# First group in halves through attention and both norms; shared products behind its logits; powers on POOL

**Profiler page.** The page is one execution under the profiler, slowest core; times in us unless marked ns, Lnnn a source line. Parts: engine busy times, 40 slices in busy tenths (PEclk is TensorE's granted clock), DMA queues, the critical chain, the costliest instruction groups (busy, mean ns, idle before and its releaser), DMA issues.

```text
span 265.5 us, 5949 instructions
## 1 busy us (share of the span) xinstructions
PE 237.4 (89%) x1678; PEld 205.4 (77%) x1678; DVE 118.1 (44%) x532; ACT 129.2 (49%) x294; POOL 162.3 (61%) x213
## 2 busy tenths in 40 slices
PE   8989989497999899988398579999999999999984
PEld 4746767366776678977287569999999999999953
DVE  3689957547484158429603033322211222237513
ACT  1586376047426534533054154655656555556650
POOL 4667878786873762457665756667555445546640
PEclk9999999898899999999979999999999999999999
DMA  5995211112645412444355445546775777689954
GB/s 164 318 428 197 61 58 47 53 48 60 190 105 141 153 37 61 127 141 130 100 150 151 119 142 152 164 140 184 210 218 161 236 207 234 201 250 358 310 188 156
DMA packets 30175, 43.45 MB, mean 164 GB/s; under 512 B 5200, under 2 KB 16208, under 8 KB 29888
## 3 DMA queue, kind: packets, MB, share of 16 engines
q1 hardware_dynamic: 25248, 33.13, 41.5%
q0 software_dynamic: 4320, 9.41, 10.2%
q10 hardware_dynamic: 576, 0.53, 0.6%
HBM read 30.44 MB, written 12.62 MB: 162 GB/s over the span
## 4 chain that ended last, share of the span: by engine, by line
PE 73%; DVE 7%; another core or an unknown queue 6%; ACT 6%; issue 6%; POOL 0%; ACTq 0%; DVEq 0%
PE bank L1111 23%; PE bank L1088 21%; PE bank L1008 8%; PE bank L1000 7%; PE bank L968 3%; PE bank L1062 3%; PE bank L1015 2%; PE bank L952 2%; ACT n L556 2%; DVE stats L653 2%; PE bank L942 2%; PE bank L1150 1%; PE bank L959 1%; ACT q L546 1%
## 5 line engine op out<-in xcount | busy, mean ns | idle before, releaser
L516 POOL DMA_INDIRECT y_rows<-y,dest x71 | 70.3, 991 | 59.2 <-ACT y L621 50.0
L1111 PE MATMUL bank<-w,hT 128*128 x568 | 75.6, 277 | 8.9 <-issue 5.4
L1111 PEld LDWEIGHTS bank<-w,hT 128*128 128x128 f32 x568 | 71.4, 193 | 12.8 <-issue 11.3
L489 POOL DMA_INDIRECT expert_rows<-n,slot x64 | 62.8, 981 | 26.2 <-issue 17.2
L1088 PE MATMUL bank<-xT,w_ring 128*128 128x128 f32 (+1 forms) x432 | 75.0, 311 | 3.2 <-ACT hT L615 3.2
L1088 PEld LDWEIGHTS bank<-xT,w_ring 128*128 128x128 f32 x432 | 59.8, 193 | 5.3 <-issue 3.4
L615 ACT ACTIVATE hT<-bank 128x512 f32<-128x512 f32 x71 | 42.3, 596 | 34.8 <-PE bank L1088 18.3
L883 DVE COPY xT<-bank 128x512 f32<-128x512 f32 (+2 forms) x19 | 12.5, 656 | 94.4 <-PE bank L1062 53.1
L621 ACT ACTIVATE y<-bank,gate 128x128 f32<-128x128 f32 x71 | 26.1, 367 | 39.8 <-PE bank L1111 19.9
L1008 PEld LDWEIGHTS bank<-sw,sT 128*128 128x128 f32 x224 | 30.5, 202 | 10.4 <-issue 10.1
L1008 PE MATMUL bank<-sw,sT 128*128 128x128 f32 x224 | 31.6, 287 | 0.2 <-issue 0.2
(11 more groups left out here) (145 smaller groups left out, 221.6 us busy)
## 6 DMA issues: line engine op xcount, KB each, us to landing
w_ring<-in_w1T SPq DMA_DIRECT2D x54, 256.0 KB
x_ring<-expert_rows SPq DMA_DIRECT2D x71, 72.5 KB
w<-in_w2T SPq DMA_DIRECT2D x2, 1024.0 KB, 12.0
kT<-y_rows SPq DMA_DIRECT2D x8, 256.0 KB
out<-xres SPq DMA_DIRECT2D x8, 256.0 KB
nT<-y_rows SPq DMA_DIRECT2D x7, 256.0 KB, 2.8
xres<-in_xP SPq DMA_DIRECT2D x3, 512.0 KB, 6.7
kT<-in_ctxT SPq DMA_DIRECT2D x3, 512.0 KB, 7.1
```

The costliest lines, as they stand in the source:

```text
L489: pool.indirect_dma_start(out=x_dram[:, :], out_offset=bass.IndirectOffsetOnAxis(ap=slot[:, i, k:k + 1], axis=0), in_=n[:, i, :], in_offse ...
L516: pool.indirect_dma_start(out=y_dram[:, :], out_offset=bass.IndirectOffsetOnAxis(ap=dest[:, b:b + 1], axis=0), in_=y[:, j], in_offset=None ...
L1111: last = pe.matmul(ps_y(b), hidden(b, c), w2[:, ds(at + c * D, D)], start=(c == 0), stop=(c == HC - 1))
```

**Old kernel.**

| | before |
|---|---|
| median of 3 runs | 266.88 us |
| lowest, highest | 264.99, 267.55 us |
| the profiled execution, its own time | 267.25 us |
| its span | 265.5 us |
| mean granted clock of TensorE | 0.981 |
| PE busy | 237.4 us (89%), 1678 matmuls |
| DVE busy | 118.1 us (44%), 532 instructions |
| ACT busy | 129.2 us (49%), 294 instructions |
| POOL busy | 162.3 us (61%), 213 instructions |

**Task.**

```python
def attn(Q, K):                      # per sequence of 64 rows
    scores = tril(K @ K.T)           # causal mask by product, no softmax
    return Q + scores @ Q

def ffn(x, ...):
    shared = silu(x @ shared_w1.T) @ shared_w2.T
    top, idx = top_k(x @ gate_w.T, 2); gates = softmax(top)
    expert_out = silu(x @ experts_w1.T) @ experts_w2.T     # per expert
    return shared + sum of the two chosen experts' outputs times their gates

x = x + tanh(g_xattn) * attn(layernorm(x), ctx)
x = x + tanh(g_ffn) * ffn(layernorm(x), ...)
```

**Change tried.** Group 0 goes through first norm, application of the scores, residual and second norm in two halves of two tiles; the second half's product goes to another PSUM bank (`ps_so[1]`). On POOL the second norm of group 0 still stands behind the routing constants; the first norms of groups 1 and 2 come behind it. POOL makes the powers of groups 3 to 5 (first norm) and 2 and 3 (second norm) between the scatters of group 0, and the Newton run of step 1 is gone. The pauses between the scatters of groups 0 to 3 are gone, and the block constants stand behind the scatters of group 0. On ScalarE the gates' tanh comes first, and the q of groups 1 and 2 behind the evacuation of nT of group 0. On TensorE ten of the 28 warming matmuls are gone; the shared products begin right behind the logits of group 0. In the expert stage a wait for all residuals counts one more.

The diff, cut to its core:

```diff
+    POWERS1, POWERS2 = 6, 4
...
+        def tiles_of(g, half):
+            return range(G) if half is None else range(half * G // 2, (half + 1) * G // 2)
+        def ps_attn(half):
+            return ps_so[1] if half == 1 else ps_q
+        def count_of(g, half=None):
+            return half + 1 if half is not None else g + 2 if g >= 0 else 0
...
-            def norm(slot_kind, done):
+            def norm(slot_kind, tiles, done):
                 slot, kind = slot_kind
-                chained(pool.tensor_tensor(rstd[:, slot, kind], var_eps[:, slot, kind], minus_half[:, :], ALU.pow))
-                pool.tensor_tensor(shift[:, slot, kind], neg_mean[:, slot, kind], rstd[:, slot, kind], ALU.mult).then_inc(done, 1)
-            def norm1(g):
-                pool.wait_ge(stats1_done, g + 1)
-                norm(first(g), shift1_done)
-            def norm2(g):
-                pool.wait_ge(stats2_done, g + 1)
-                norm(second(g), shift2_done)
+                t = slice(tiles[0], tiles[-1] + 1)
+                chained(pool.tensor_tensor(rstd[:, slot, kind, t], var_eps[:, slot, kind, t], minus_half[:, t], ALU.pow))
+                pool.tensor_tensor(shift[:, slot, kind, t], neg_mean[:, slot, kind, t], rstd[:, slot, kind, t], ALU.mult)\
+                    .then_inc(done, 1)
+            def norm1(g, half=None):
+                pool.wait_ge(stats1_done, count_of(g, half))
+                norm(first(g), tiles_of(g, half), shift1_done)
+            def norm2(g, half=None):
+                pool.wait_ge(stats2_done, count_of(g, half))
+                norm(second(g), tiles_of(g, half), shift2_done)
...
-            norm1(0)
+            norm1(0, 0)
+            norm1(0, 1)
+            routing_constants()
+            norm2(0, 0)
+            norm2(0, 1)
             norm1(1)
-            routing_constants()
-            norm2(0)
             norm1(2)
             norm2(1)
-            norm1(3)
-            block_constants()
             for g in range(GROUPS):
                 pool.wait_ge(slots_done, g + 1)
                 for i, (t, k) in enumerate([(t, k) for t in range(G) for k in range(K if g < GB else 1)]):
                     scatter_x(g, t, k)
-                    if i % 2 == 1 and g < GROUPS - 1:
+                    if (g, i) == (0, 0):
+                        norm2(2)
+                        norm1(3)
+                    if (g, i) == (0, 2):
+                        norm1(4)
+                    if (g, i) == (0, 4):
+                        norm2(3)
+                        norm1(5)
+                    if i % 2 == 1 and GB <= g < GROUPS - 1:
                         pause()
+                if g == 0:
+                    block_constants()
...
             def centre_and_scale(g):
                 slot, kind = first(g)
-                if g < GROUPS // 2:
-                    act.wait_ge(shift1_done, g + 1)
-                else:
-                    act.wait_ge(pairs_done, g // 2 - 1)
-                at_least(act, attn_psum, g - 1)
-                for t in range(G):
-                    act.activation(q[:, g % 2, t * D:(t + 1) * D], xres[:, tile(g, t)], ACT.Identity,
-                                   bias=shift[:, slot, kind, t:t + 1], scale=rstd[:, slot, kind, t:t + 1]).then_inc(q_done, 1)
+                if g >= POWERS1:
+                    act.wait_ge(pairs_done, 1)
+                at_least(act, attn_psum, count_of(g - 2))
+                for half in (0, 1) if g == 0 else (None,):
+                    if g < POWERS1:
+                        act.wait_ge(shift1_done, count_of(g, half))
+                    for t in tiles_of(g, half):
+                        act.activation(q[:, g % 2, t * D:(t + 1) * D], xres[:, tile(g, t)], ACT.Identity,
+                                       bias=shift[:, slot, kind, t:t + 1], scale=rstd[:, slot, kind, t:t + 1]).then_inc(q_done, 1)
             def normalise(g):
                 slot, kind = second(g)
-                if g < 2:
-                    act.wait_ge(shift2_done, g + 1)
-                else:
-                    act.wait_ge(pairs_done, g // 2)
-                for t in range(G):
-                    act.activation(n[:, g * G + t, 0:D], xres[:, tile(g, t)], ACT.Identity,
-                                   bias=shift[:, slot, kind, t:t + 1], scale=rstd[:, slot, kind, t:t + 1]).then_inc(n_done, 1)
+                if g >= POWERS2:
+                    act.wait_ge(pairs_done, g // 2 - 1)
+                for half in (0, 1) if g == 0 else (None,):
+                    if g < POWERS2:
+                        act.wait_ge(shift2_done, count_of(g, half))
+                    for t in tiles_of(g, half):
+                        act.activation(n[:, g * G + t, 0:D], xres[:, tile(g, t)], ACT.Identity,
+                                       bias=shift[:, slot, kind, t:t + 1], scale=rstd[:, slot, kind, t:t + 1]).then_inc(n_done, 1)
...
-            centre_and_scale(0)
             act.wait_ge(g_in, 16)
             act.activation(tanh_g[:, :], tanh_g[:, :], ACT.Tanh).then_inc(tanh_done, 1)
             act.wait_ge(tanh_done, 1)
             act.activation(half_g[:, :], tanh_g[:, 1:2], ACT.Copy, scale=0.5).then_inc(tanh_done, 1)
             act.wait_ge(tanh_done, 2)
-            centre_and_scale(1)
+            centre_and_scale(0)
             normalise(0)
-            centre_and_scale(2)
             for s in range(GROUPS):
                 evacuate_nT(s)
                 some = units_of(s)
-                if s % 2 == 0:
-                    if s == 0:
-                        normalise(1)
+                if s == 0:
+                    centre_and_scale(1)
+                    after_units(some[:4])
+                    centre_and_scale(2)
+                    after_units(some[4:])
+                    normalise(1)
+                elif s == 1:
+                    after_units(some[:2])
+                    centre_and_scale(3)
+                    after_units(some[2:4])
+                    normalise(2)
+                    after_units(some[4:])
+                    centre_and_scale(4)
+                elif s == 2:
+                    after_units(some[:4])
+                    normalise(3)
+                    centre_and_scale(5)
+                    after_units(some[4:])
+                elif s % 2 == 0:
                     if in_range(s + 3):
                         centre_and_scale(s + 3)
                     after_units(some[:4])
-                    if s > 0 and in_range(s + 1):
+                    if in_range(s + 1):
                         normalise(s + 1)
+                    after_units(some[4:])
                 else:
                     after_units(some[:4])
                     if in_range(s + 1):
                         normalise(s + 1)
                     if in_range(s + 3):
                         centre_and_scale(s + 3)
-                after_units(some[4:])
+                    after_units(some[4:])
...
-            def mean_variance(g, slot_kind, which, part_done):
+            def raw_statistics(g, half, which, part_done):
+                for t in tiles_of(g, half):
+                    dve.bn_stats(stats[:, which, g % 2, t, :], xres[:, tile(g, t)]).then_inc(part_done, 1)
+            def aggregate(g, half, slot_kind, which, part_done):
                 slot, kind = slot_kind
-                for t in range(G):
-                    dve.bn_stats(stats[:, which, g % 2, t, :], xres[:, tile(g, t)]).then_inc(part_done, 1)
-                dve.wait_ge(part_done, G * (2 * g + 1))
-                for t in range(G):
+                tiles = tiles_of(g, half)
+                earlier = 2 * (G * g + tiles[0])
+                dve.wait_ge(part_done, earlier + len(tiles))
+                for t in tiles:
                     dve.bn_aggr(mv[:, slot, kind, t, :], stats[:, which, g % 2, t, :]).then_inc(part_done, 1)
-                dve.wait_ge(part_done, G * (2 * g + 2))
-            def for_power(slot_kind):
+                dve.wait_ge(part_done, earlier + 2 * len(tiles))
+            def for_power(g, half, slot_kind):
                 slot, kind = slot_kind
-                dve.tensor_scalar(neg_mean[:, slot, kind], mv[:, slot, kind, :, 0], -1.0, None, ALU.mult)
-                return dve.tensor_scalar(var_eps[:, slot, kind], mv[:, slot, kind, :, 1], EPS, None, ALU.add)
-            def statistics1(g):
+                tiles = tiles_of(g, half)
+                t = slice(tiles[0], tiles[-1] + 1)
+                dve.tensor_scalar(neg_mean[:, slot, kind, t], mv[:, slot, kind, t, 0], -1.0, None, ALU.mult)
+                return dve.tensor_scalar(var_eps[:, slot, kind, t], mv[:, slot, kind, t, 1], EPS, None, ALU.add)
+            def raw_statistics1(g, half=None):
                 dve.wait_ge(x_in[load_of[g]], 16)
-                mean_variance(g, first(g), 0, stats1_part)
+                raw_statistics(g, half, 0, stats1_part)
+            def end_statistics1(g, half=None):
```

(108 more changed lines are left out.)

**Effect.** Slower: a run takes 3.8% more time than it did.

The changed kernel takes 278.13 us (median of 10 runs) against 267.74 us of the kernel before in the same rounds. The ratio is 1.038, 95% interval 1.032 to 1.043. The forecast was 263.8 us. Where some runs of a kernel lie well above its fastest, medians include them and ratios leave them out, and no ratio is given where fewer than three runs are left.

What follows compares the result with a forecast made beforehand. In the first 21 us a chain of waits was taken as the bound, with no engine full. About 2.1 us net from earlier logits and perhaps 1 us from the Newton run gave 266.9 - 3.1 = 263.8 us, range 259.5 to 268.5.

Steps and rivals of the forecast that it cites:

- The head start in the first group: First group: with norm and residual in halves, gate logits start near 15.2 us, 3.0 us earlier.
- TensorE is nearly full, so what is won ahead is mostly kept: Ahead of the expert stage: TensorE busy 9.75 of 10 us from 50 us, so gains before the logits mostly last.
- Without pauses POOL gives back time, which pays for its extra powers: Scatters on POOL: about 0.5 us given back per pair of scatters, covering the added powers.
- The 3.52 us at 46.3 us: TensorE issued nothing for 3.52 us at 46.30 us; this and the lower clock behind it (0.83) should stay.
- The slow side: Scatter loop: late POOL powers hold back q and n of groups 2 to 5, TensorE idles; 270 us, slower chance 0.14.
- the expert stage keeps its own pace: Expert stage: starts about 3 us earlier, with its own pace unchanged.
- The 1 us that I gave to the removed Newton run: VectorE ahead of group 1's routing: removing the 3 us run closes perhaps 1 us of TensorE's small gaps.
- the gain forecast for the halves: First group: logits 3.0 us earlier, less one 0.9 us apply of the scores moved behind them, about 2.1 us net.

**Why the prediction was wrong.**

The main cause of the 3.8% is that TensorE's finished signals reach ScalarE and VectorE late while POOL issues row scatters one after another, and that the change both packed those scatters closer and piled up a backlog of them. The late signals are read from the traces; that the scatters hold them back rests on the runs that changed nothing but the pauses or stops between them, and by what path they do is open. In the changed kernel a 0.17 us matmul ended at 53.8 us and VectorE got its signal at 68.4 us. In the ten microseconds from 60 us TensorE worked 1.08 us. The expert stage then began at 109.8 us instead of 101.4 us, which is 8.4 of the 9.2 us by which the profiled execution grew. On a second chip the same signal was 14.6 us late again.

- **The head start in the first group was right, and larger than said.** I expected the gate logits of group 0 near 15.2 us instead of 18.2 us, since the first norm, the residual and the second norm of that group went in two halves; they came at 14.5 us. Halves of two tiles have shorter powers too: 0.69 us against 1.01 us.
- **"TensorE is nearly full, so what is won ahead is mostly kept" failed.** The stage is not bound by TensorE but by hand-overs from it. At the logits of group 3 the lead was still 3.3 us (46.5 against 49.8 us). At those of group 4 it had become a lag of 6.2 us (69.5 against 63.3 us).
- **"Without pauses POOL gives back time, which pays for its extra powers" is the step that failed.** I priced the pauses as lost POOL time only. With the powers of groups 2 to 5 back on VectorE, leaving the pauses out raised the ratio to the kernel before from 1.001 to 1.022. In the kernel before, taking out the pauses alone made it 1.4% slower. The powers did not come free either: with the pauses in place, moving those same powers from VectorE to POOL, with the order of work that goes with them, raised the ratio from 1.001 to 1.017. The powers themselves were not awaited for long (3.2 us for n in the whole changed kernel, 0.2 us for q); they and the block constants behind them (3.9 us) delayed the scatters. The scatters of group 1 began at 45.7 us instead of 36.7 us, and then those of groups 1 and 2 ran in one row. How much of the 1.6% is the powers' and how much the constants' place was not measured.
- **The 3.52 us at 46.3 us in which TensorE stood in the kernel before, left standing as a gap without a cause, were the clue.** That trace has ScalarE 3.1 us in a wait with a releaser that the profile can't name ("remote"), for a transpose that had ended 3.9 us before its signal came: the kernel before has the same stall, small. I read the label "issue" on TensorE's row and did not look at who else stood still.
- **The slow side was given 0.14, and its story was a different one.** I named late powers and 270 us. What was late was TensorE's own signal.
- **The clock made it worse.** TensorE stood from 53.8 to 56.9 us. Its granted clock was 1.00 up to 53.8 us and 0.50, the lower of its two levels, 1.2 GHz, from 56.9 us, through the second idle time (60.6 to 69.5 us) and up to 76.2 us. So when work came back at 69.5 us it was slow: a pair of shared products took 1.77 us instead of 1.02 us. Up to the expert stage TensorE was busy at the lower level for 13.9 us, against 6.8 us in the kernel before; as a block of eight products took 1.92 us there and 1.05 us at the higher level, my estimate is that about 3 of the 8.4 us are the clock's, as a consequence of the late signals. The Trainium skill (TensorE: Matmul & The Clock Gate, section HAM oscillation — how this bites in real kernels) describes a wait that throttles the engine so that the next stretch of work starts cold. This trace agrees: at 69.5 us work started at 0.50, and the stretch from 70 to 80 us has 0.69.
- **That the expert stage keeps its own pace was right:** 164.9 us after its first product against 164.1 us.
- **The 1 us that I gave to the removed Newton run (VectorE's run for the reciprocal roots) was not seen.** The run was never taken out without its powers going to POOL, and that exchange cost 1.6%. With the run back, the pauses in, and the halves kept, the kernel was level with the one before (1.001, interval 0.994 to 1.009), so the gain forecast for the halves did not show in the time either.

Two things stay open. The first is what the halves and early products are worth alone: in the level kernel the block constants stood ahead of a power that group 3 needed, and TensorE stood 5.15 us near 22 to 27 us for it, so a gain may be hidden there. The second is by what path scatters hold back TensorE's signals. It was shown only that without pauses the bunches of late signals came within 3 us of the end of a row of scatters, and that when POOL was made to stop at 57.9 us the signal came at 59.6 us. Stopping POOL ahead of each of three groups did not lower the total (1.031), since a 10.7 us wait opened later instead. Not every late signal waited for the end of a row: some arrived within one, with the pauses in most of them did, and a pause after every fourth scatter left waits of 15.7 and 14.6 us and gave 1.042. How long a given stall will be was not explained.

**What to carry to other kernels.**

A gap in the profile in which several engines stand at once, with a releaser that the profile can't name, can be a late signal and not slack. Compare the end of the awaited work with the end of the wait, and look for what runs through the gap undisturbed (here POOL's scatters) before packing that work closer. An idle-looking pause between DMA issues can be what keeps other engines going, and work put between scatters can delay them into a backlog, so price both by what the waiting engines do. A lead of a few microseconds is only kept if the stage's hand-overs are on time.

**What the runs showed of the hardware.**

- Semaphore increments of TensorE arrived up to 14.6 us after the matmul's end while POOL issued an indirect scatter every 1.27 us, whereas in the same time ScalarE's signals to TensorE were prompt: its transposes began 0.6 us after ScalarE had begun to write n.
- Of the signals that ended a wait and came over 0.8 us after their work, from 20 to 110 us in all the traces, all but one were TensorE's. The one was VectorE's own, 1.75 us late, in the kernel before without its pauses.
- DMA bandwidth was not short meanwhile: the DMA share was 0.12 and 39 GB/s in the stretch from 60 to 70 us. No packet of the instruction queues is recorded there either.
- The stall repeats to a tenth of a microsecond: waits of 15.8, 8.4 and 4.8 us and a delay of 14.6 us on two chips.
- The granted clock of TensorE fell to 0.50 in the 3.1 us in which it stood from 53.8 us, and was 1.00 again from 76.3 us, after TensorE had been at work again since 69.5 us.
- A gap of 0.73 us after every second scatter (0.45 us pause and the issue) cut the loss by 2.1% in one order of the work, and left a 9.1 us wait standing in another.
